# A reordered setup with wider loads, node work per block and a two-part feature copy, in a two-layer graph kernel

**Trace summary.** One profiled execution on the slowest core, in us unless ns is written; L12 is line 12 of the kernel. 1 busy time (PEld: TensorE's weight loads), 2 busy tenths in 40 slices (PEclk: granted clock), 3 DMA queues, 4 the chain that ended last, 5 costly groups with the idle time before them and its releaser, 6 DMA issues. The chain is left out here.

```text
span 3221.4 us, 64746 instructions
## 1 busy us (share of the span) xinstructions
PE 2687.6 (83%) x11485; PEld 1596.9 (50%) x11485; DVE 2605.1 (81%) x6056; ACT 1717.7 (53%) x5201; POOL 1721.2 (53%) x1683
## 2 busy tenths in 40 slices
PE   0177888899898889888777775999999999999986
PEld 0054444445444444477556654444444444444446
DVE  3316999999999999843776761999999999999974
ACT  2133333333333333322333333888888888888864
POOL 0006777777777777601000002777777777777730
PEclk9999999999999999965899998999999999999995
DMA  9434566666666566700589886333333333333340
GB/s 321 151 93 81 98 97 98 98 98 98 96 100 95 100 98 98 80 16 0 158 218 222 223 224 171 88 88 87 88 88 87 89 88 87 88 89 87 88 41 25
DMA packets 625441, 349.79 MB, mean 109 GB/s; under 512 B 440783, under 2 KB 570478, under 8 KB 624229
## 3 DMA queue, kind: packets, MB, share of 16 engines
q0 software_dynamic: 80816, 191.51, 27.6%
q1 hardware_dynamic: 320094, 72.78, 13.4%
q10 hardware_dynamic: 224462, 84.67, 10.2%
HBM read 269.80 MB, written 138.18 MB: 127 GB/s over the span
## 5 line engine op out<-in xcount | busy, mean ns | idle before, releaser
L597 PE MATMUL pa<-msg,hot 128*125 128x449 f32 (+1 forms) x3328 | 1420.6, 571 | 183.5 <-DVE msg L1221 129.0
L549 POOL DMA_INDIRECT ring<-table,ring x832 | 849.1, 1021 | 504.9 <-DMA table<-xp 251.7
L597 PEld LDWEIGHTS pa<-msg,hot 128*125 128x125 f32 x3328 | 597.2, 189 | 827.6 <-issue 673.4
L868 ACT ACTIVATE gsh<-ring 128x160 f32<-128x160 f32 x832 | 287.8, 416 | 557.3 <-DMA ring<-table,ring 460.2
L1151 DVE TENSOR_TENSOR acc<-acc,pa 125x449 f32 (+1 forms) x832 | 545.2, 655 | 7.8 <-PE pa L597 7.3
L579 POOL DMA_INDIRECT ring<-rows,idx x416 | 427.3, 1027 | 189.5 <-issue 189.5
L579 POOL DMA_INDIRECT x_all<-rows,idx x416 | 427.3, 1027 | 126.7 <-issue 125.8
L597 PE MATMUL pw<-fc,hT 64*128 64x192 f32 (+1 forms) x3328 | 431.3, 358 | 0.0
L878 ACT ACTIVATE gsh<-x_all 128x160 f32<-128x160 f32 x1248 | 408.4, 420 | 0.1
L878 ACT ACTIVATE gsh<-ring 128x160 f32<-128x160 f32 x1248 | 408.4, 421 | 0.0
L597 PE MATMUL pw<-x_all,hot 125*128 x1664 | 330.0, 329 | 94.0 <-issue 83.2
(11 more groups left out here) (212 smaller groups left out, 3344.4 us busy)
## 6 DMA issues: line engine op xcount, KB each, us to landing
rows<-msg ACTq DMA_DIRECT2D x208, 320.0 KB, 4.8
keyb<-keyD SPq DMA_DIRECT2D x104, 256.0 KB, 4.4
ordE<-in_edge_attr POOLq DMA_DIRECT2D x10, 2500.0 KB, 48.6
rows<-ordE SPq DMA_DIRECT2D x208, 64.0 KB
rows<-ordE ACTq DMA_DIRECT2D x208, 64.0 KB
ring<-table,ring POOLq DMA_INDIRECT x832
ring<-ord SPq DMA_DIRECT2D x416, 16.0 KB
ring<-ordM SPq DMA_DIRECT2D x416, 10.0 KB
```

The lines of the kernel that those rows point to most:

```text
L549: pool.indirect_dma_start(gath[:, u % SL, t * F:(t + 1) * F], None, table, bass.IndirectOffsetOnAxis(ap=src_t, axis=0)).then_inc(gathered[ ...
L597: return nc.tensor.matmul(o, l, r, start=start, stop=stop)
L868: last = nc.scalar.activation(x_sh0[:, b2, t, :], gath[:, u2 % SL, t * F:(t + 1) * F], ACT.Copy, scale=rowsM[:, u2, t * META:t * META + 1])
```

**Timings so far.**

| what | value |
|---|---|
| time, median of 3 runs | 3232.05 us (3221.82 to 3240.07) |
| time of the profiled execution | 3223.1 us |
| span of the profiled execution | 3221.4 us |
| 0 to 90 us: busy DVE, ACT, PE | 30.63, 25.03, 0.00 us |
| 90 to 180 us: busy DVE, ACT, PE | 25.75, 18.81, 29.66 us |
| 180 to 260 us: busy DVE, ACT, PE | 10.48, 24.95, 58.27 us |
| 400 to 1350 us (first edge loop): busy DVE, ACT, PE | 878.85, 358.43, 845.11 us |
| 0 to 90 us: DMA share, GB/s | 0.89, 299 |
| mean granted TensorE clock | 0.951 of full speed |

**Reference program.**

```python
f0 = x0 @ Wl1_0 * a * inv8                       # node work of layer 0, a = node_vec1
f1 = einsum('num,uv->nvm', x1, Wl1_1) * a * inv32
sc = concat([x0 @ Wsc0 * a * inv8, einsum('num,uv->nvm', x1, Wsc1) * a * inv32])
w  = silu(edge_attr_16 @ Wfc1) @ Wfc2            # per edge; sh = edge_attr_4
e0, e1 = f0[src], f1[src]                        # gather by src
mid = [w0*e0*sh0, w3*(e1.sh1)/sqrt(3), w1*e0*sh1, w2*e1*sh0]
mean = segment_sum(mid, dst) / count(dst)        # scatter by dst
x = layernorm(x + sc + alpha * conv(mean))
# layer 1: sh1 = sqrt(3) * edge_attr_3 / norm(edge_attr_3),
# w = relu(edge_attr_64 @ W_fc1) @ W_fc2, gather by dst, scatter by src
x = layernorm(x + layer1(x, edge_attr_3, edge_attr_64, src, dst))
```

**Change tried.**

- Loads of 125 partitions are issued as two DMAs, of 112 and 13 partitions; keys, x and `edge_attr_3` come first, and the load of one number of each node becomes a contiguous load of 25 rows that TensorE transposes.
- The layer-0 node weights are loaded from ScalarE's queue, with a semaphore of their own.
- The copy of `edge_attr_64` (10 DMAs at the start) becomes two, issued after x and `edge_attr_4` have landed; the loop waits for the first, and for the second before step 40.
- The counts of both keys are split, 12 blocks on DVE and 13 on ACT. The tables of the second key are made after the node work.
- Node work runs block by block, with two matmuls where there were four, three evictions where there were two, and without a copy of x. SP issues the stores of `table`.
- `ord16` and `ordM` are written in other shapes: 1250-element pieces, and 8 DMAs of 16 partitions.

```diff
+        def wide(eng, to, frm, signal):
+            for a, b in ((0, WIDE), (WIDE, EP)):
+                eng.dma_start(to[a:b], frm[a:b]).then_inc(signal, 16)
...
-            sp.dma_start(dst_i, kd).then_inc(s_keys, 16)
-            sp.dma_start(src_i, ks).then_inc(s_keys, 16)
+            wide(sp, dst_i, kd, s_keys[0])
+            wide(sp, src_i, ks, s_keys[1])
+            wide(sp, x_sb[:, :].rearrange("p (b f) -> p b f", f=F), x.rearrange("(b p) f -> p b f", p=BN), s_x)
+            sp.dma_start(attr_r, node_vec1.rearrange("(b p) f -> b (p f)", p=BN)).then_inc(s_attr, 16)
+            wide(sp, st[:, :, :].rearrange("p g w -> p (g w)"), edge_attr_3.rearrange("(p c) m -> p (c m)", p=EP), s_e3)
...
-            with nc.allow_non_contiguous_dma(reason="one number of each node"):
-                sp.dma_start(attr[:, :].unsqueeze(2), node_vec1.rearrange("(b p) f -> p b f", p=BN)).then_inc(s_x, 16)
...
+            sp.dma_start(same(ord16[0:E, :], 1250), same(edge_attr_16, 1250)).then_inc(s_ident, 16)
+
+            def store_table(g):
+                sp.wait_ge(s_ev[0], 3 * GB * (g + 1))
+                sp.dma_start(table.rearrange("(b p) f -> p b f", p=BN)[:, g * GB:(g + 1) * GB, :],
+                             xp[:, g * GB * F:(g + 1) * GB * F].rearrange("p (b f) -> p b f", f=F)).then_inc(s_table, 16)
+            for g in range(2):
+                store_table(g)
             sp.wait_ge(s_meta, 2)
             sp.wait_ge(s_meta4, 1)
-            sp.dma_start(ordM[0:E, :].rearrange("(p c) w -> p (c w)", p=EP), meta.rearrange("p c m -> p (c m)")).then_inc(s_ident, 16)
+            om = ordM[0:E, :].rearrange("(p c) w -> p (c w)", p=EP)
+            for p in range(0, EP, 16):
+                q = min(p + 16, EP)
+                sp.dma_start(om[p:q, :], meta[p:q, :, :].rearrange("p c m -> p (c m)")).then_inc(s_ident, 16)
+            for g in range(2, NG):
+                store_table(g)
...
-            n = E // CHUNKS
-            for c in range(CHUNKS):
-                pool.dma_start(ordE[c * n:(c + 1) * n, :].rearrange("(a r) w -> a (r w)", a=400),
-                               edge_attr_64[c * n:(c + 1) * n, :].rearrange("(a r) w -> a (r w)", a=400)).then_inc(s_ident64, 16)
+            def same(frm, a, w):
+                return frm.rearrange("r w -> (r w)").rearrange("(a b w) -> b a w", a=a, w=w)
+            first = FIRST * UN * STEP
+            pool.wait_ge(s_x, 32)
+            pool.wait_ge(s_e4, 32)
+            pool.dma_start(same(ordE[0:first, :], 16, 1024), same(edge_attr_64[0:first, :], 16, 1024)).then_inc(s_ident64[0], 16)
+            pool.dma_start(same(ordE[first:E, :], 70, 1136), same(edge_attr_64[first:E, :], 70, 1136)).then_inc(s_ident64[1], 16)
...
+            def node_prep():
+                pe.wait_ge(s_x, 32)
+                for b in range(NB + 1):
+                    if b < NB:
+                        if b >= 2:
+                            pe.wait_ge(s_xc[0], b - 1)
+                        nc.tensor.transpose(pz[0:S, b % 2, 0:BN], x_sb[:, b * F:b * F + S], ident[0:BN, 0:BN])
+                        nc.tensor.transpose(pz[0:96, b % 2, 128:128 + BN], x_sb[:, b * F + S:(b + 1) * F], ident[0:BN, 0:BN]).then_inc(s_xt[0], 1)
+                    if b >= 1:
+                        q = b - 1
+                        pe.wait_ge(s_xc[0], b)
+                        if q == 0:
+                            pe.wait_ge(s_scaled, 1)
+                        if q >= 2:
+                            pe.wait_ge(s_ev[0], 3 * (q - 1))
+                        mm(pa[0:BN, q % 2, 0:2 * S], xT[0:S, q % GB, 0, :], node_s[0][:, :])
+                        mm(pa[0:BN, q % 2, 2 * S:2 * S + 192], xT[0:96, q % GB, 1, :], node_v[0][:, :]).then_inc(s_mm[0], 1)
+
+            tables(0)
+            node_prep()
+            tables(1)
+            pe.wait_ge(s_tabs, 2)
+            pe.wait_ge(s_scaled, 2)
             pe.wait_ge(s_w, 16 * N_W)
-            pe.wait_ge(s_scaled, 1)
-
-            groups(pe, lambda g: node_prep_group(0, g))
...
+            for k, w in enumerate((Wl1_1, Wsc1, W_nl1, W_skip1)):
+                for m in range(3):
+                    act.dma_start(raw_v[m:96:3, k, :], w).then_inc(s_w0, 16)
+            act.dma_start(raw_s[:, 0, :], Wsc0).then_inc(s_w0, 16)
+            act.dma_start(raw_s[:, 1, :], Wl1_0).then_inc(s_w0, 16)
...
-            dve.wait_ge(s_ident, 16 * 2)
+            count(1)
+            dve.wait_ge(s_ident, 16 * 9)
             dve.wait_ge(s_ordered, 1)
             clear()
+            count_rest(1)
+            tables(1)
```

More of the change, by code:

```diff
@@ L64 @@
 READ = (7, 1)
-N_W = 31
+N_W0, N_W = 14, 17
+WIDE = 112
+HALF = 12
+FIRST = 5
 def gnn_kernel(nc, x, src, dst, edge_attr_16, edge_attr_3, edge_attr_4, edge_attr_64, node_vec1,
@@ L198, in gnn_kernel @@
         next_i = acc[:, 2 * EC:3 * EC].bitcast(I32)
-        blk = [acc[:, 3 * EC:4 * EC], acc[:, 4 * EC:5 * EC]]
+        blk = [acc[:, 3 * EC:4 * EC], hot_all[0:EP, :, :].rearrange("p b w -> p (b w)")[:, 0:EC]]
+        ones_row = acc[:, 4 * EC:5 * EC]
+        attr_r = xT[0:NB, GB - 1, 1, :]
+        idle = [xn[:, :, :].rearrange("p g f -> p (g f)"), sT[0:EP, :, :].rearrange("p b w -> p (b w)")[:, 0:EC]]
         gflat = gsh[:, :, :, :].rearrange("p b t w -> p (b t w)")
@@ L235, in gnn_kernel @@
         po = pw[0:BN, :, :, :].rearrange("p b t w -> p (b t) w")[:, 0:GB, :]
-        s_keys = sem("s_keys")
+        s_keys = [sem("s_keys0"), sem("s_keys1")]
+        s_attr = sem("s_attr")
         s_next = sem("s_next")
@@ L241, in gnn_kernel @@
         s_e3 = sem("s_e3")
+        s_w0 = sem("s_w0")
         s_w = sem("s_w")
@@ L328, in gnn_kernel, with turns @@
         block = ctx.enter_context(nc.Block())
-        def turns(eng, k, body, after):
+        def wide(eng, to, frm, signal):
+            for a, b in ((0, WIDE), (WIDE, EP)):
+                eng.dma_start(to[a:b], frm[a:b]).then_inc(signal, 16)
+        def turns(eng, k, body, after, midway=None):
             for u in range(UN):
                 body(u, u, 0)
-            with eng.Fori(1, WHOLE[k]) as i:
+            if midway:
+                with eng.Fori(1, FIRST) as i:
+                    for u in range(UN):
+                        body(i * UN + u, u, i)
+                midway()
+            with eng.Fori(FIRST if midway else 1, WHOLE[k]) as i:
                 for u in range(UN):
@@ L405, in _ @@
             sp.dma_start(next_i[EP - 1:EP, 0:last], dst[E - EC + 1:E].rearrange("(a c) -> a c", a=1)).then_inc(s_next, 16)
-            sp.dma_start(x_sb[:, :].rearrange("p (b f) -> p b f", f=F), x.rearrange("(b p) f -> p b f", p=BN)).then_inc(s_x, 16)
-            with nc.allow_non_contiguous_dma(reason="one number of each node"):
-                sp.dma_start(attr[:, :].unsqueeze(2), node_vec1.rearrange("(b p) f -> p b f", p=BN)).then_inc(s_x, 16)
[L409 to L416, removed]
+            wide(sp, ea4.rearrange("p c m -> p (c m)"), edge_attr_4.rearrange("(p c) m -> p (c m)", p=EP), s_e4)
             sp.dma_start(node_s[1][:, 0:S], W_nl0).then_inc(s_w, 16)
@@ L437, in _, with same @@
             sp.dma_start(rows1[NROW:NROW + TILE, :], tail_row).then_inc(s_tailw, 16)
[L439 to L442, removed]
+            def same(frm, w):
+                return frm.rearrange("(a r) w -> a (r w)", a=16).rearrange("a (b w) -> b a w", w=w)
+            sp.dma_start(same(ord16[0:E, :], 1250), same(edge_attr_16, 1250)).then_inc(s_ident, 16)
[5 more added lines that the diff above has]
+                store_table(g)
             sp.wait_ge(s_meta, 2)
             sp.wait_ge(s_meta4, 1)
-            sp.dma_start(ordM[0:E, :].rearrange("(p c) w -> p (c w)", p=EP), meta.rearrange("p c m -> p (c m)")).then_inc(s_ident, 16)
+            om = ordM[0:E, :].rearrange("(p c) w -> p (c w)", p=EP)
[4 more added lines that the diff above has]
+                store_table(g)
             sp.wait_ge(s_tailw, 16 * 4)
-            sp.wait_ge(s_ident, 16 * 2)
-            sp.wait_ge(s_ident64, 16 * CHUNKS)
+            sp.wait_ge(s_ident, 16 * 9)
+            sp.wait_ge(s_ident64[0], 16)
             sp.wait_ge(s_tabs, 1)
@@ L517, in _ @@
             with pool.If(unsorted != 0):
-                pool.wait_ge(s_ident, 16 * 2)
-                pool.wait_ge(s_ident64, 16 * CHUNKS)
+                pool.wait_ge(s_ident, 16 * 9)
+                for n in range(2):
+                    pool.wait_ge(s_ident64[n], 16)
                 d16 = edge_attr_16.rearrange("(p c) f -> p (c f)", p=EP)
@@ L538, in _ @@
             pool.sem_inc(s_ordered, 1)
+            pool.wait_ge(s_tabs, 1)
+            pool.wait_ge(s_scaled, 2)
             pool.wait_ge(s_table, 16 * NG)
@@ L727, in _, with tables @@
-            last.then_inc(s_tab, 1)
-            pe.wait_ge(s_tabs, 1)
+            pe.wait_ge(s_attr, 16)
+            nc.tensor.transpose(banks[0:BN, 1, 1, 450:475], attr_r, ident[0:NB, 0:NB]).then_inc(s_attr, 1)
+            def tables(k):
+                pe.wait_ge(s_cnt, k + 1)
```

(110 more changed lines are left out.)

81 lines of the change are left out of this document (12 added, 69 removed).

**Estimate beforehand.** Setup DMA traffic until 142 us, not the node-work chain (135 to 140 us), was taken to bound the first product, at about 150 us instead of 266.47; saving about 116 of 3232.05 us gives 3115 us, range 3085 to 3155 us.

**Effect.** New time over old: 0.9714, so faster.

The kernel after takes 3143.35 us (median of 4 runs, 3134.2 to 3148.16), the kernel before 3232.78 us beside it. The ratio is 0.9714 with a 95% interval of 0.9694 to 0.9734: 89 us faster. The profiled execution took 3134.2 us, the fastest of the four, and has a span of 3132.5 us, 88.9 us under that of before (whose profiled execution was near the fast end too).

The account below looks back on a forecast made before the run.

Parts of the forecast that it names:

- The queue: Ahead of the first edge loop: one tiny strided load occupies the load queue's issue for 106.26 us, delaying weights to 145.11 us.
- The keys: At the start: block numbers wait for keys until 56.65 us behind ten feature copies; keys should now land in under 10 us.
- Node work: Ahead of the first loop: PE starts at about 60 us, 2 us a block instead of 4.1, ending near 110 us.
- The DMA bound: Setup traffic: 5.6 MB of loads until some 25 us, then copies and stores at about 325 GB/s for 117 us, until 142 us.
- The tail: From first gather to first product: 8.0 us in the kernel before; first product now expected at about 150 us.
- The gathers: Start of the first loop: issued from the feature copy's queue, the first gather lands no earlier than the DMA traffic's end, 142 us.
- The sum: Whole kernel: first product at about 150 us instead of 266.47 us saves about 116 us of 3232.05; likeliest 3115 us.
- The way to end slower that was named: First loop: remaining copy and displaced traffic lengthen each of 208 steps by 0.75 us, 156 us; about 3272 us; slower 0.02.

**Why the prediction was right in its direction and 28 us off in its size.**

**The main cause of the measured outcome** is that node work, which ran behind the feature copies and the slow loads that followed them, now runs under the setup's DMA traffic. Before, the ten feature copies had landed by 90 us, the traffic then fell to 98, 81 and 42 GB/s in the slices up to 120 us, and node work ran only from 155.9 to 251.1 us. Now it runs from 58.8 to 111.7 us, while DMA is nine tenths busy until 140 us, and the start of the edge loop follows the end of that traffic: first product at 186.3 us instead of 266.5 us, 80.2 of the 88.9 us between the two profiled spans. That the overlap counts, and not the early start of node work by itself, fits the kernel after with its copies issued at once: there node work ran 40 us later, for the most part still under the traffic, and the kernel took 3134.54 us.

It takes several parts together. Waiting with the copies alone, in the kernel before, gave 3230.75 us, the contiguous load alone 3234.34 us; letting SP issue the stores of `table` on top of the deferred copies gave 3197.32 us, and splitting the store of `ordM` as well 3188.44 us, by the intervals not told apart from that. Taken back in the kernel after, the split of `ordM` cost 17 us and the stores by SP 12.5 us. The 45 us from 3188.44 to 3143.35 us belong to what is left together: contiguous load, loads of 112 and 13 rows, weights on ScalarE's queue, split counts, node work by blocks, the copies' new shapes. Which of these carries how much was not separated, but the traces show where most of it arises. With the copies deferred, SP's stores and the split `ordM` the kernel before issues its copies at 64.3 us, when x and `edge_attr_4` have landed, and the kernel after, which waits for the same two, at 36.4 us. That is 28 us, and VectorE's clearing, which waits for `ordM` to land, starts 28 us apart too (187.9 and 159.9 us). The first products are 35.7 us apart; the other 7.7 us pass behind that clearing, in the last stores of `table`, whose node work ended only at 183.3 us. By these traces the faster loads are most of what is left, and node work by blocks little; no run changed the loads alone to show it.

**The queue.** The prediction held that one strided load occupied the load queue for 106 us and so delayed the weights. This step failed. With a contiguous load in its place in the kernel before the issue there took 103.24 us; with the copies deferred and the strided load kept, 29.26 us; with the strided load put back into the kernel after it took 0.35 us and the kernel 3147.58 us. What the row of before showed was a queue that was held up, at whatever stood next in it. In the kernel before with its copies deferred, loads of 125 rows kept the engines three tenths busy or less at about 100 GB/s with no copy in flight; in the kernel after, with rows split into 112 and 13, they were eight to nine tenths busy in the first 30 us. No run changes the split of the loads alone. The weights were in use early, at 29.28 us, but ScalarE issues them from its own queue now, so that says nothing about the strided load.

**The keys.** Under 10 us was forecast, 4.78 us measured. The reason given, that they had waited behind the ten feature copies, fits the kernel before: with the copies deferred and nothing else changed its keys were there at 9.27 us instead of 56.65 us. But deferring was not needed for it: with the copies issued at once in the kernel after they were there at 4.54 us. So the new loads or the copies' new shape do it too; the two were not separated.

**Node work.** Start near 60 us, 2 us a block and end near 110 us were forecast; 58.82 us, 52.9 us for 25 blocks (2.1 us each) and 111.72 us were measured. The 2 us was a guess without a row behind it, and it came out. The 4.1 us a block that it started from counted the way from the last eviction to the first gather in; node work itself took 95.2 us before, 3.8 us a block.

**The DMA bound** was the right one, mis-sized at its beginning. Forecast: loads until 25 us, then 117 us of copies and stores, until 142 us. Measured: copies issued at 36.4 us, after four slices of 180, 233, 181 and 102 GB/s, then 121.5 us, until 157.9 us: 16 us late. In its last 18 us, from 140 us on, the engines were busy only 0.59 of the time at 198 GB/s, with the stores of `table`, still of 125 rows, in flight beside the copy; no run splits them.

**The tail** was mis-sized most: 8.0 us were taken from the first gather and the first product of before, 28.4 us were measured (157.9 to 186.3 us). The step that failed is that it took the first gather for the last thing that the first product waits for. Before, the row loads had started at 199.60 us, long before the table was complete at 258.47 us. Now they start at 163.77 us, behind the landing of `ordM` and the last stores of `table`; 7.6 us later the first gather is issued, and 14.9 us behind that comes the first product, as ScalarE needs the rows of three steps before it. Most of the tail, 22.5 us, is thus the row loads and the work on them, which had been hidden behind node work. The stores of `table` that were moved to SP ahead of these loads are some 4 us of it: VectorE's clearing, which waits for the landing of `ordM` like the row loads, started at 159.91 us. Making the second key's tables ahead of that 10.06 us clearing left the first product at 185.52 us, so that chain did not set it. Row loads issued ahead of the last stores of `table`, or stores of `ordM` ahead of the first ones, were not run.

**The gathers** were expected to be held behind the copy in their queue. The trace doesn't show that: the first one was issued at 171.39 us, released by the row loads, after the copy had landed.

**The sum.** 16 us and 20 us late make 36 us, first product 186.3 us instead of 150 us. Behind the first product the span is 8.7 us shorter (2946.2 for 2954.9 us), which was not forecast; the first loop varies by 15 us over the eleven traces, so no cause is given for it, and that it made the miss smaller is luck. The net is the 28 us between 3115 and 3143.35 us. The way to end slower that was named, steps of the first loop 0.75 us longer, did not come: from the first product to GpSimd's first work behind the loop 1108.5 us passed, before 1114.3 us.

**What to carry to other kernels.**

A long row of a DMA issue tells that the queue was held up there, not that this transfer is slow: look at the busy share of the DMA engines and at what else is in flight before blaming it. Don't issue stores from the stream that computes while the DMA engines are full: moving them off ScalarE was worth 33 us in the kernel before with its copies deferred, and moving them back cost 12.5 us in the kernel after. Look also at what stands ahead of the loads that the next stage waits for; here the last stores of `table` held them up by some 4 us, and by 10 us in the kernel before with its copies deferred and SP storing `table`. When a setup overlaps as well as this one, what is left is its traffic (157.9 us) and the tail behind it (28.4 us), so ask of that tail which loads and which work were hidden before and are not now.

**What the runs showed that was not expected.**

- In the kernel before with its copies deferred, the issue of one store held ScalarE's whole stream for 61.17 us, with the copies and a store of 125 rows in flight.
- In the same run transfers of 125 rows kept the 16 DMA engines two to three tenths busy and moved 96 to 140 GB/s with no feature copy in flight; from 40 to 140 us of the kernel after, with copies of other shapes in flight, it was 310 to 390 GB/s.
- Two changes that looked necessary by the profile of before, deferred copies and the contiguous load, moved the time by at most 0.15% where each was tried alone.
